# A one-core macaron layer: down projections summed in two halves, a new order of steps, and some of GpSimd's work on VectorE

### Which function is being tuned?

```python
x = x + 0.5 * ffn(layernorm(x))     # ffn: (silu(x @ wg.T) * (x @ wu.T)) @ wd.T, hidden 384, weights int / 127
x = x + attn(layernorm(x))          # qkv with bias, rotary turn of q and k, 16 heads of 8, softmax, projection
x = x + 0.5 * ffn(layernorm(x))     # the same ffn weights
# x: (16, 512, 128) float32
```

### What does the change do?

The down projections are summed in two halves of 256 columns, each in its own turn of the PSUM banks and each read by an addition of its own. Within a step the sums with V ("pv") stand first for all batches together. Many steps move by one to twelve, and the placing of the operands goes into four steps, one for each group of heads. For batch 0, both norms, the first split, the rotary turn and the splits of k and q go to VectorE, as do the third norm and split of the last batch. GpSimd sets the blanks of the first operand buffers at the start. ScalarE's queue issues the placing of k for batch 0. TensorE no longer waits at its start for the scaled bias, and it waits for the weights at the first gate. From xT2 to the splits and vAug, batch 1 stands 9 steps later, and its placing 5.

```diff
 WHEN = [
-    ("load", 0, -110), ("stats1", 0, -105), ("stats1", 1, -104), ("aggr1", 0, -103), ("norm1", 0, -103),
-    ("xT1", 0, -75), ("split1", 0, -75),
+    ("load", 0, -118), ("stats1", 0, -115), ("stats1", 1, -114), ("aggr1", 0, -113), ("norm1", 0, -105),
+    ("xT1", 0, -87), ("split1", 0, -87),
...
-    ("down1", 0, -63), ("down1", 1, -63), ("down1", 2, -61), ("down1", 3, -61), ("ffn1", 0, -60.5),
-    ("stats2", 0, -60), ("stats2", 1, -59.5), ("aggr2", 0, -59), ("norm2", 0, -59), ("res", 0, -58),
-    ("xT2", 0, -54), ("qkv", 0, -53), ("qkv", 1, -53), ("qkv", 2, -51), ("qkv", 3, -51),
+    ("down1", 0, -63), ("down1", 1, -63), ("ffn1", 0, -62.5), ("down1", 2, -61), ("down1", 3, -61), ("ffn1", 1, -60.5),
+    ("stats2", 0, -61), ("stats2", 1, -60), ("aggr2", 0, -59.5), ("norm2", 0, -59), ("res", 0, -58),
+    ("xT2", 0, -54), ("qkv", 0, -53), ("qkv", 1, -53), ("qkv", 2, -51), ("qkv", 3, -49),
...
-    ("place", 0, -32), ("vAug", 0, -31),
+    ("place", 0, -32), ("vAug", 0, -31), ("place", 1, -28), ("place", 2, -23), ("place", 3, -16),
...
-    ("stats3", 0, 40), ("stats3", 1, 41), ("aggr3", 0, 41), ("norm3", 0, 42),
-    ("xT3", 0, 47), ("split3", 0, 47),
+    ("stats3", 0, 40), ("stats3", 1, 40.5), ("aggr3", 0, 41), ("norm3", 0, 41),
+    ("xT3", 0, 45), ("split3", 0, 45),
...
-    ("down2", 0, 55), ("down2", 1, 55), ("down2", 2, 57), ("down2", 3, 57), ("ffn2", 0, 57.5), ("store", 0, 58),
+    ("down2", 0, 55), ("down2", 1, 55), ("ffn2", 0, 55.5), ("down2", 2, 57), ("down2", 3, 57), ("ffn2", 1, 57.5), ("store", 0, 58),
 ] + [("pv", 4 * g + t, 8 * g + 2 * t + 2) for g in range(GROUPS) for t in range(T)]
+
+
+
+SECOND = {"xT2": 9, "qkv": 9, "rope": 9, "kT": 9, "kSplit": 9, "qT": 9, "qSplit": 9, "vAug": 9, "place": 5}
+
+
+ON_DVE = {("norm1", 0), ("split1", 0), ("norm2", 0), ("rope", 0), ("kSplit", 0), ("qSplit", 0),
+          ("norm3", B - 1), ("split3", B - 1)}
 
 
 def plan():
 
     at = {}
     for b in range(B):
-        for what, x, when in sorted(WHEN, key=lambda e: (e[0] != "pv", e[0] in ("oCopy", "oT", "oDiv"))):
-            at.setdefault(STEPS * b + when, []).append((what, b, x))
+        for what, x, when in WHEN:
+            late = SECOND.get(what, 0) if b == 1 else 0
+            at.setdefault(STEPS * b + when + late, []).append((what, b, x))
+    for steps in at.values():
+        steps.sort(key=lambda st: (st[0] != "pv", st[0] in ("oCopy", "oT", "oDiv")))
...
-        if what in DENSE_USERS and not (what.startswith("down") and x):
+        if what in DENSE_USERS and not (what.startswith("down") and x % 2):
             use[st] = len(use)
-        if what in DENSE_USERS and not (what.startswith("down") and x < T - 1):
-            done[(what, b, 0) if what.startswith("down") else st] = len(done)
+        if what in DENSE_USERS and not (what.startswith("down") and x % 2 == 0):
+            done[(what, b, x - 1) if what.startswith("down") else st] = len(done)
...
+        def normalize(eng, ns, st):
+
+            what, b, x = st
+            n = int(what[-1]) - 1
+            src = (x_in[b % 2], x_ffn1, x_attn)[n]
+            if b >= 1:
+                wait_dense(eng, (f"xT{n + 1}", b - 1, 0))
+            eng.wait_ge(rstd_ready[n], b + 1)
+            settle(eng)
+            for t in range(T):
+                ins = ns.tensor_scalar(x_hat[n][:, t, :], src[:, t, :], mean_var[n][:, t, 0:1],
+                                       rstd[n][:, t:t + 1], ALU.subtract, ALU.mult)
+            ins.then_inc(hat_ready[n], 1)
+
+        def split(eng, ns, st):
+
+            what, b, x = st
+            k = what[-1] if what in ("split1", "split3") else what[0]
+            wait_read(eng, (f"xT{k}" if k in "13" else f"{k}T", b, 0))
+            if k in "kq":
+
+                for g in range(GROUPS):
+                    wait(eng, placed[g], 16 * PLACE_DMAS * b)
+            ns.tensor_copy(hi[k][:], whole[k][:]).then_inc(split_hi[k], 1)
+            eng.wait_ge(split_hi[k], b + 1)
+            ns.tensor_tensor(lo[k][:], whole[k][:], hi[k][:].bitcast(F32), ALU.subtract).then_inc(split_ready[k], 1)
+
+        def rope(eng, ns, st):
+
+            what, b, x = st
...
+            if x == 0:
+                if b == 0:
+                    eng.wait_ge(tables_in, 16 * 4)
+                    eng.wait_ge(dequantized, 2)
+                wait_read(eng, ("qkv", b, 3))
+                ns.tensor_tensor(qk, qk, b_qkv[:, 0:2 * C].unsqueeze(1).broadcast_to([P, T, 2 * C]),
+                                 ALU.add).then_inc(rope_part, 1)
...
-                    for g in range(GROUPS):
-                        for k, parts in (("q", (hi, hi, lo)), ("k", (hi, lo, hi))):
-                            for part, src in enumerate(parts):
-                                move(operand[k][n][part:P:PARTS, g, :], src[k][head_strip(g), :]).then_inc(placed[g], 16)
-                        move(operand["q"][n][MAX_ROW:P:16, g, :], zeros[:]).then_inc(placed[g], 16)
+                    for part, src in enumerate((hi["q"], hi["q"], lo["q"])):
+                        move(operand["q"][n][part:P:PARTS, p, :], src[head_strip(p), :]).then_inc(placed[p], 16)
+                    move(operand["q"][n][MAX_ROW:P:16, p, :], zeros[:]).then_inc(placed[p], 16)
+                    if b > 0:
+                        sp.wait_ge(split_ready["k"], b + 1)
+                        for part, src in enumerate((hi["k"], lo["k"], hi["k"])):
+                            move(operand["k"][n][part:P:PARTS, p, :], src[head_strip(p), :]).then_inc(placed[p], 16)
...
+            nc.gpsimd.memset(ones[:].bitcast(F32), 1.0).then_inc(set_once, 1)
+            nc.gpsimd.memset(zeros[:].bitcast(F32), 0.0).then_inc(set_once, 1)
+
+            def blank(n):
+
...
+            blank(0)
+
             def setup():
...
+                elif (what, b) in ON_DVE:
+                    return
...
+                elif what == "place" and b == 0:
+                    act.wait_ge(split_ready["k"], 1)
+                    act.wait_ge(set_once, SET_FIRST)
+                    for part, src in enumerate((hi["k"], lo["k"], hi["k"])):
+                        act.dma_start(operand["k"][0][part:P:PARTS, x, :].bitcast(F32),
+                                      src[head_strip(x), :].bitcast(F32)).then_inc(placed[x], 16)
...
-            dve.wait_ge(weights_in, 16 * 5)
-            nc.vector.tensor_scalar(rows_ffn, rows_int, W_SCALE, None,
-                                    ALU.mult).then_inc(dequantized, 1)
-            dve.wait_ge(tables_in, 16 * 4)
-            nc.vector.tensor_scalar(b_qkv[:, 0:C], b_qkv[:, 0:C], Q_SCALE, None, ALU.mult).then_inc(dequantized, 1)
-
             def setup():
+
+                dve.wait_ge(weights_in, 16 * 5)
+                nc.vector.tensor_scalar(rows_ffn, rows_int, W_SCALE, None,
+                                        ALU.mult).then_inc(dequantized, 1)
+
+            def setup_lo():
 
                 dve.wait_ge(weights_ready, 2)
                 for k, bank_of in (("gate", max_ps[0]), ("up", max_ps[1])):
                     nc.vector.tensor_tensor(w_lo[k][:], bank_of[:, 0:HID], w_hi[k][:].bitcast(F32),
                                             ALU.subtract).then_inc(weights_lo, 1)
+                dve.wait_ge(tables_in, 16 * 4)
+                nc.vector.tensor_scalar(b_qkv[:, 0:C], b_qkv[:, 0:C], Q_SCALE, None, ALU.mult).then_inc(dequantized, 1)
 
             def run(st):
                 what, b, x = st
+                if st == ("norm1", 0, 0):
+                    setup()
+                elif st == ("split1", 0, 0):
+                    setup_lo()
...
+                elif what.startswith("norm") and (what, b) in ON_DVE:
+                    normalize(dve, nc.vector, st)
+                elif what in ("split1", "split3", "kSplit", "qSplit") and (what, b) in ON_DVE:
+                    split(dve, nc.vector, st)
+                elif what == "rope" and (what, b) in ON_DVE:
+                    rope(dve, nc.vector, st)
...
-                    st = ("down1", b, 0)
+                    st = ("down1", b, 2 * x)
                     k = bank(st)
                     wait_dense(dve, st)
                     wait(dve, res_ready, b)
-                    nc.vector.tensor_tensor(flat(x_ffn1), dense_ps[k][:], flat(x_in[b % 2]), ALU.add).then_inc(dense_read[k], 1)
+                    nc.vector.tensor_tensor(halves(x_ffn1, x), dense_ps[k][:, half_cols(x)], halves(x_in[b % 2], x),
+                                            ALU.add).then_inc(dense_read[k], 1)
...
-            pe.wait_ge(dequantized, 2)
+            pe.wait_ge(dequantized, 1)
...
+                    if st == ("gate1", 0, 0):
+                        pe.wait_ge(weights_ready, 6)
+                        pe.wait_ge(weights_lo, 2)
...
-                    k = bank((what, b, 0))
+                    k = bank((what, b, x // 2 * 2))
                     if x == 0:
                         wait_read(pe, ("up" + what[-1], b, J - 1))
                     for j in range(J):
```

(77 more changed lines are left out.)

### What does the profiler show before the change?

The page is one execution under the profiler, slowest core; times in us unless marked ns, Lnnn a source line. Parts: engine busy times, 40 slices in busy tenths (PEclk is TensorE's granted clock), DMA queues, the critical chain, the costliest instruction groups (busy, mean ns, idle before and its releaser), DMA issues. The chain is left out here.

```text
span 1209.6 us, 18358 instructions
## 1 busy us (share of the span) xinstructions
PE 1044.6 (86%) x6349; PEld 491.3 (41%) x6349; DVE 879.3 (73%) x1812; ACT 719.5 (59%) x1351; POOL 549.9 (45%) x599
## 2 busy tenths in 40 slices
PE   3368989898989999898989999898989899888984
PEld 2234434444434344444434344444444343333333
DVE  2138788787878888887878788787878787688412
ACT  1111677666676767676666667576666667576650
POOL 5756254734463644536353635547354617120202
PEclk8676999999999999999999899999999999799786
DMA  1020102020201102020202011020202010110000
GB/s 55 13 64 17 50 3 64 10 56 11 59 17 41 35 24 52 11 62 13 56 11 54 23 30 45 11 65 10 56 11 65 3 48 19 35 31 11 2 9 9
DMA packets 27323, 38.12 MB, mean 32 GB/s; under 512 B 8096, under 2 KB 9760, under 8 KB 27232
## 3 DMA queue, kind: packets, MB, share of 16 engines
q1 hardware_dynamic: 27232, 36.96, 11.7%
HBM read 5.34 MB, written 4.19 MB: 8 GB/s over the span
## 5 line engine op out<-in xcount | busy, mean ns | idle before, releaser
L500 DVE TENSOR_REDUCE neg_max<-max_ps 128x1 f32<-128x512 f32 x1024 | 666.5, 685 | 202.4 <-PE max_ps L625 199.1
L441 ACT ACTIVATE probs<-exp_ps 128x512 f32<-128x512 f32 x1024 | 557.1, 598 | 217.2 <-PE exp_ps L613 215.3
L613 PE MATMUL exp_ps<-q_op,k_op 32*128 32x512 f32 x1024 | 319.2, 508 | 21.6 <-ACT probs L441 21.4
L625 PE MATMUL max_ps<-k_op,q_op 32*128 32x512 f32 x1024 | 329.7, 511 | 3.5 <-DVE neg_max L500 2.8
L641 PE MATMUL pv_ps<-probs,v_aug 128*32 128x512 f32 x2048 | 282.3, 624 | 1.2 <-ACT probs L441 1.2
L613 PEld LDWEIGHTS exp_ps<-q_op,k_op 32*128 32x128 f32 x1024 | 126.4, 186 | 277.9 <-ACT probs L441 190.0
L625 PEld LDWEIGHTS max_ps<-k_op,q_op 32*128 32x128 f32 x1024 | 130.6, 187 | 24.6 <-DVE neg_max L500 20.7
L354 POOL TENSOR_SCALAR var_eps<-mean_var 128x4 f32<-128x4 f32 x48 | 11.2, 234 | 274.8 <-DVE mean_var L556 274.6
L530 DVE SCALAR_TENSOR_TENSOR silu<-tanh,dense_ps 128x512 f32<-128x512 f32 x96 | 65.2, 679 | 61.2 <-ACT tanh L474 61.2
L668 PE MATMUL dense_ps<-w_downT,hid 128*128 128x128 f32 x768 | 102.8, 285 | 6.1 <-DVE hid L537 4.5
L668 PEld LDWEIGHTS dense_ps<-w_downT,hid 128*128 128x128 f32 x768 | 91.5, 193 | 22.3 <-issue 16.6
(11 more groups left out here) (99 smaller groups left out, 1172.9 us busy)
## 6 DMA issues: line engine op xcount, KB each, us to landing
q_op<-q_hi SPq DMA_DIRECT2D x128, 64.0 KB
k_op<-k_hi SPq DMA_DIRECT2D x128, 64.0 KB
x_in<-L_attn_x SPq DMA_DIRECT2D x16, 256.0 KB, 2.7
q_op<-q_lo SPq DMA_DIRECT2D x64, 64.0 KB
k_op<-k_lo SPq DMA_DIRECT2D x64, 64.0 KB
out<-y_out SPq DMA_DIRECT2D x16, 256.0 KB, 2.0
q_op<-zeros SPq DMA_DIRECT2D x64, 16.0 KB
q_op<-max_rows SPq DMA_DIRECT2D x64, 16.0 KB
```

The source lines that it names most:

```text
L441: nc.scalar.activation(probs[:, t, hs, :], exp_ps[n % N_EXP][:], ACT.Exp).then_inc(exp_done, 1)
L500: nc.vector.tensor_reduce(neg_max[x // PAIR_TILES][:, t, 4 * half + hs:4 * half + hs + 1], max_ps[m % N_MAX][:], AX_X, ALU.max, negate=Tru ...
L613: nc.tensor.matmul(exp_ps[n % N_EXP][:], operand["k"][b % 2][head_strip(hs), g, tile(t)], operand["q"][b % 2][head_strip(hs), g, :], start ...
L625: nc.tensor.matmul(max_ps[m % N_MAX][:], operand["q"][b % 2][head_strip(hs), g, tile(t)], operand["k"][b % 2][head_strip(hs), g, :], start ...
```

### What were the times without the change?

| | |
|---|---|
| time, median of 3 runs | 1202.03 us (1201.96 to 1202.49) |
| the profiled execution: its time, its span | 1211.47 us, 1209.6 us |
| TensorE busy | 1044.6 us (86% of the span) |
| VectorE busy | 879.3 us (73%) |
| ScalarE busy | 719.5 us (59%) |
| GpSimd busy | 549.9 us (45%) |

### Faster or slower?

Faster: a run takes 6.8% less time than it did.

The changed kernel takes 1121.27 us (median of 4 runs, 1119.88 to 1123.46) against 1202.26 us of the kernel before on the same chip: a ratio of 0.9325, 95% interval 0.9306 to 0.9344. It is 81 us faster, where 28 us were forecast and the range ended at 1163 us. The profiled execution after took 1120.56 us, its span is 1118.7 us; the profiled execution before was 9 us above its own median, so the two spans differ by 91 us.

The account below looks back on a forecast made before the run. The prediction took TensorE to bound the long stretch, busy 548.83 of 600 us, so little could be won there. Start 22, tail 3 and stretch 3 us made 28 us: 1174 us, 8 times in 10 between 1163 and 1185.

Parts of the forecast that it names:

- The steady state, counted at 3 us: The long stretch where TensorE is the bound: 3 us of its 51 idle us won, sign not certain.
- the halved down sums: In the long stretch, down sums hold a bank for a shorter time; counted at 3 us, sign not certain.
- The start, counted at 22 us: Batch 0's chain before the first max tile: terms of about 25 us, less perhaps 3 for batch 1's feed-forward.
- The first max tile: End of the start's chain: forecast at about 59.5 us instead of 81.49 us, moving everything behind it.
- The rotary turn on VectorE: In the start: four pieces taking some 5.5 instead of 10 us, a gain of 4.5 us.
- The split of q: In the start: begins 3 us behind the turn on VectorE instead of about 8.5, a gain of 5.5 us.
- The two norms: In the start: 0.9 us each on VectorE instead of 3.14 on GpSimd, giving back about 4.5 us.
- The tail: Behind the long stretch: last norm, split and half additions give about 3 us.
- The rival: New order makes TensorE wait over 1.8 us in each of 16 batches, ending at about 1208 us; slower: chance 0.06.

### Why was the prediction wrong?

The main cause: in the steady state TensorE, which bounds the kernel, waited 5.7 us in every batch of 66.5 us, mostly for one of the two PSUM banks of the dense results, and the change took 3.8 us of that away (22.8 us of idle time in four batches became 7.4). With two changes of order alone put into the kernel before, xT1 (the turn of the first norm's result) twelve steps earlier and the pv sums (those with V) ahead of the gates, it took 1162.2 instead of 1203.6 us, and the idle time of four batches fell to 11.3 us: half of the 81 us came from there.

- **The steady state, counted at 3 us, is the step that failed.** The prediction read that TensorE was busy 549 of 600 us and concluded that little could be won there. The 51 idle us were the answer, not the rest: they return in every batch at the same places, and in 1050 us they come to some 90, four times what was counted for the start. The first exp of batch 0 to the last exp took 1052.8 us before and 979.9 after, 72.9 us less; 7 of them are three batches of before that ran partly at a lower clock, and 12 are matmuls of the last three batches, which ran at a mean clock of 0.89 before and 0.97 after. The prediction took only the halved down sums for a gain and gave no price to xT1's new step and the new order within a step. The runs price them: where the changed kernel took 1121.3 us, it took 1145.1 with xT1 alone put back, 1138.5 with the pv sums alone put back behind the gates, and 1133.9 with the third norm and its split alone put back. The halved sums were priced too low as well: with whole down sums alone it took 1135.4, 14 us more and not 3.
- **Why an order can be worth so much.** TensorE's work comes in one list. Ahead of the third gate it stood 1.39 us until silu had read a bank, with 1.07 us of pv sums behind it that need none; with pv in front 0.40 us were left. xT1 stood between the third up and the down sums, where both banks were in use, and waited 1.10 us; twelve steps earlier it waits for nothing. The Trainium skill, "PSUM — Partial Sum Buffer", section "Engine vs sequencer instructions", says that matmuls start and complete in program order. The trace agrees: no pv sum passed the waiting gate in 1.39 us. The Trainium skill, "Perfetto Trace Analysis", section "Optimization Strategy", says that the same gap repeating on the engine that should be saturated can mean that there is not enough SBUF or PSUM for the next tile. The trace agrees, with sixteen waits for silu to read a PSUM bank in four batches, 13.2 of the 22.8 idle us. No bank was added, though: other work was put into the gap.
- **The start, counted at 22 us, gave 15.** The first max tile was forecast at 59.5 us and came at 60.45. But the 42 max tiles ahead of the first exp then took 46.2 us (60.45 to 106.62) instead of 40.0 (81.49 to 121.47): the forecast carried the first tile's gain through to the end of the start, and 6 us of it were given back behind it. TensorE's idle time in this stretch is 10.8 us instead of 6.2, and 4.37 of them are one wait for VectorE to read a max tile. VectorE itself stood 4.08 us ahead of the statistics of batch 3 (counted from 0), which the new table puts ten steps earlier, because that batch's input had not landed: its load waits until GpSimd has done the second norm of batch 1 (63.34 to 66.46 us), and was issued only at 66.49 us. The timeline after:

```profile
66.49 0.33 SPq L369 DMA_DIRECT2D x_in<-L_attn_x  x1
...
69.22 0.49 DVE L613 BATCH_NORM_STATS2 stats<-x_in 128x6 f32<-128x128 f32 x2 [4.08 <-DMA x_in<-L_attn_x]
...
70.35 1.39 PE L690 MATMUL max_ps<-k_op,q_op 32*128 32x512 f32 x2 [4.37 <-DVE neg_max L556]
```

  To put these steps back alone was not tried, and it need not give the 6 us back: with the start parts alone (batch 0 and the last norm on VectorE, the early blanks and the later batch 1, but the steps, the order and the whole down sums of before) the longest wait for a max tile is 2.4 us, yet the same tiles took 45.4 us (62.21 to 107.60), with TensorE busy for 39.0 of them at a mean clock of 0.53, where the changed kernel has 35.4 at 0.61.
- **Terms of the start.** The rotary turn on VectorE was estimated at 5.5 us and took 5.1 (41.49 to 46.56 us). The split of q was to start 3 us behind the turn instead of 8.5, and did (49.52 us); but in the 8.5 us of before GpSimd did a norm of batch 2, not of batch 1 as the prediction read, for 3.1 us, and two other splits besides. The two norms were to give back 4.5 us: the first took 1.12 us instead of 3.14, but the second 3.32, with GpSimd at work beside it, so they gave 2 us.
- **The tail** was forecast at 3 us and gave 3.1.
- **The rival**, that the new order makes TensorE wait in every batch, had the right place and the wrong sign. Its sum does not meet its time either: a wait of 1.8 us in each of 16 batches is 29 us, which only eats the 28 us forecast and ends near 1203 us; 1208 us would need 2.1 us.

The start parts alone took 1190.9 us: 13 of the 81 us; the rest came with the step table, the order and the halves.

### What carries over to other kernels?

A bounding engine that is busy 91% of a long stretch has its gain in the other 9% if those waits repeat in every round: list its waits over a few rounds, multiply by the rounds, and only then call the stretch finished. Where the wait is for a buffer that another engine has yet to read, work of the same engine that does not need that buffer can be put in front of it, and work that does can go to a step where the buffers are free. Price every line of a change of order by such a wait, and carry a gain at one mark on to the next one before it is counted.

### What did the runs show of the hardware?

A norm on VectorE or on GpSimd takes longer while the other of the two works. Pieces of 128x128 take 0.34 us each on VectorE where GpSimd rests, but up to 1.42 us while GpSimd prepares the residual and splits; GpSimd's own pieces, 0.79 us, take up to 2.44 us while VectorE does the turn of batch 0. The instructions that write x_hat in the kernel after (duration in ns: min/median/max, first and last start):

```profile
L287 DVE TENSOR_SCALAR x_hat<-x_in,mean_var,rstd x4: 340/341/346, 9.0 to 9.8; 128x128 f32<-128x128 f32 x4
L287 DVE TENSOR_SCALAR x_hat<-x_ffn,mean_var,rstd x4: 334/901/1423, 30.7 to 33.7; 128x128 f32<-128x128 f32 x4
...
L287 POOL TENSOR_SCALAR x_hat<-x_in,mean_var,rstd x4: 792/1180/2444, 40.3 to 43.4; 128x128 f32<-128x128 f32 x4
```

The Trainium skill, "SBUF — State Buffer", section "Who interferes with whom", has the two engines share one pair of ports under an exclusive lock, and counts a tensor_scalar on VectorE that runs in a 2-port mode, and a tensor_tensor there with both inputs in SBUF, among what contends with GpSimd. These rows agree, in both directions; in which mode the norm ran no row shows.

The granted clock of TensorE is not the same in all batches. In the profiled execution of the kernel before, two batches (248.0 to 317.2 and 650.8 to 720.0 us) had a mean of 0.95 of full speed, so for a part of them the lower level of 1.2 GHz, and took 69.2 us, a third a mean of 0.97 and 67.8 us, where a batch at 1.00 takes 66.5. In the kernel after, the stretch from 400 to 1000 us had 1.00 throughout. With the start parts alone, batch 0 had a mean of 0.77 and took 71.2 us. There the clock fell right behind a wait of 2.26 us for a DMA (at 139.35 us): a score matmul takes 0.50 us there and 0.79 from 141.40 us on. In the kernel before it fell between 265.7 and 268.5 us, where TensorE had waited no longer than 0.4 us at a time since 240 us. So what the drops follow stays open.
